# Eight masks between the projections, a later scaling of the query weights, and first products on ones

### What is the reference?

```python
h = relu(layernorm(x))
q, k, v = (h @ W.T + b, split into 4 heads, for Wq, Wk, Wv)
s = clip(q @ k.T / sqrt(64), -10, 10)       # by chunks of 256 keys
s = where(adj == 0, -10, s)
ctx = sum over chunks of softmax(s) @ v     # softmax inside each chunk
x = x + layernorm(ctx @ Wo.T + bo + h) * gamma + beta
# second layer
h = relu(layernorm(x)); Wh = h @ W          # 4 heads
e = leaky_relu(ei + ej); e = where(adj > 0, e, -9e15)
x = x + elu(softmax(e) @ Wh)
```

### Which lines change?

Eight masks instead of four are made between the projections, some of them between a block's key copy and its value copy. The masks left for the passes stand at other chunks: 4, 4, 4, 3, 5, 3 and 1 in the first seven passes where there were 6, 4, 5, 3, 4, 3 and 3. The scaling of the query weights stands behind the moments of the second block. TensorE's ten first products read a tile of ones, written first of all on VectorE, instead of the identity, and TensorE waits for the identity behind them and no longer for the first moments.

```diff
-FIRST_MASKS = 4
-FIRST_BOUNDS = (0, 1, 3, 4, 4)
-MASKS = ((2, 0, 1, 1, 0, 1, 0, 1), (0, 1, 0, 1, 0, 1, 0, 1), (1, 1, 0, 1, 0, 1, 0, 1),
-         (0, 1, 0, 0, 0, 1, 0, 1), (0, 1, 0, 1, 0, 1, 0, 1), (0, 1, 0, 0, 0, 1, 0, 1), (0, 1, 1, 1, 0, 0, 0, 0))
+FIRST_MASKS = 8
+AFTER_K = ((), (2, 3), (5,), (7,))
+AFTER_V = ((0, 1), (4,), (6,), ())
+MASKS = ((0, 1, 0, 1, 0, 1, 0, 1), (0, 1, 0, 1, 0, 1, 0, 1), (0, 1, 0, 1, 0, 1, 0, 1),
+         (0, 1, 0, 0, 0, 1, 0, 1), (1, 1, 0, 1, 0, 1, 0, 1), (0, 1, 0, 0, 0, 1, 0, 1), (0, 1, 0, 0, 0, 0, 0, 0))
...
         @block.tensor
         def _(pe):
-            pe.wait_ge(ident_in, 16)
...
-            pe.wait_ge(x_var, 2)
-            keep_busy(pe, held, ps_n[:, 1, :], 10)
+            pe.wait_ge(ones_set, 1)
+            for _ in range(10):
+                pe.matmul(ps_n[:, 1, 0:P], held.ones[:, :], held.ones[:, :], start=True, stop=True)
+            pe.wait_ge(ident_in, 16)
             turn_h(0)
...
+            dve.memset(held.ones[:, :], 1.0).then_inc(ones_set, 1)
             dve.memset(eps[:, :], EPS).then_inc(lim_set, 1)
-            dve.memset(held.ones[:, :], 1.0).then_inc(ones_set, 1)
             dve.memset(held.lift[:, :], LIFT).then_inc(lim_set, 1)
             moments_x(0, 2, x0_in[0])
             moments_x(2, TI, x0_in[1])
-            dve.wait_ge(wq_in, 16)
-            dve.tensor_scalar(wqT[:, :, :], wqT[:, :, :], DH ** -0.5 / SPAN, None, ALU.mult).then_inc(wq_scaled, 1)
             dve.wait_ge(x_nb, 2)
...
             moments_x(1 * TI, 2 * TI, x_in[1])
+            dve.wait_ge(wq_in, 16)
+            dve.tensor_scalar(wqT[:, :, :], wqT[:, :, :], DH ** -0.5 / SPAN, None, ALU.mult).then_inc(wq_scaled, 1)
...
             for b in range(NI):
                 save_k(b)
+                for g in AFTER_K[b]:
+                    mask(g)
                 save_v(b)
-                for g in first_masks(b):
+                for g in AFTER_V[b]:
                     mask(g)
```

More of the change, by code:

```diff
@@ L249, in masks_through @@
         return FIRST_MASKS + sum(len(masks_of(k)) for k in range(step + 1))
-    def first_masks(b):
-        return range(FIRST_BOUNDS[b], FIRST_BOUNDS[b + 1]) if b >= 0 else ()
     def due(what, it, c):
```

### What does the profiler show before the change?

How to read it: one execution, slowest core, us unless ns; L and a number is a source line. 1 busy time by engine, 2 the same in 40 slices (tenths; PEclk the granted TensorE clock), 3 DMA queues, 4 the chain that set the end, 5 groups by cost and what they waited for, 6 DMA issues and landing times. The chain is left out here.

```text
span 599.9 us, 11630 instructions; the slowest of 8 cores (595.3 to 599.9 us)
## 1 busy us (share of the span) xinstructions
PE 558.3 (93%) x4594; PEld 223.6 (37%) x4594; DVE 489.2 (82%) x629; ACT 286.4 (48%) x546; POOL 290.8 (48%) x194
## 2 busy tenths in 40 slices
PE   3999999999999889997989997997999999999995
PEld 2563333333343324443333433674222333333331
DVE  4547898999977898777798676564999999999974
ACT  2434556655655757654666655446951261201202
POOL 1203387886988698686798786630000400400401
PEclk9999999999999999999999998999999999999998
DMA  8621322224220123210132001813800020030001
GB/s 216 165 75 35 107 71 76 59 71 123 72 66 24 37 86 109 68 39 20 36 126 69 1 1 28 140 37 95 137 1 1 3 61 11 2 69 3 19 19 36
DMA packets 37878, 36.18 MB, mean 60 GB/s; under 512 B 19504, under 2 KB 27568, under 8 KB 37824
## 3 DMA queue, kind: packets, MB, share of 16 engines
q1 hardware_dynamic: 37824, 35.43, 22.7%
HBM read 29.36 MB, written 4.23 MB: 56 GB/s over the span
## 5 line engine op out<-in xcount | busy, mean ns | idle before, releaser
L1082 POOL TENSOR_TENSOR pair_sum<-ex 128x1024 f32<-128x1024 f32 x62 | 146.6, 2377 | 90.6 <-DVE m L680 49.1
L700 DVE SCALAR_TENSOR_TENSOR ex<-ps_s,mask_log 128x1024 f32<-128x1024 f32 x128 | 154.7, 1210 | 40.3 <-PE ps_s L460 37.1
L924 ACT ACTIVATE ex<-ex 128x1024 f32<-128x1024 f32 x128 | 135.3, 1057 | 109.0 <-DVE ex L700 108.7
L460 PE MATMUL ps_s<-qT,kT 64*128 64x512 f32 x512 | 130.4, 624 | 2.3 <-DVE ex L700 1.8
L1324 PE MATMUL ps_n<-pr,hT 128*32 128x512 f32 x1024 | 122.6, 597 | 1.2 <-DVE pr L1401 1.2
L475 PE MATMUL ps_n<-ex,vt 128*32 128x512 f32 x1024 | 123.2, 599 | 0.5 <-ACT num L932 0.5
L1401 DVE SCALAR_TENSOR_TENSOR pr<-rho,tau,m 128x2048 f32<-128x2048 f32 x48 | 112.3, 2394 | 0.0
L1563 POOL TENSOR_TENSOR fill<-whall,einv 128x512 f32<-128x512 f32 x8 | 20.4, 2564 | 157.7 <-DVE einv L1420 157.7
L460 PEld LDWEIGHTS ps_s<-qT,kT 64*128 64x128 f32 x512 | 43.9, 187 | 65.3 <-issue 52.1
L1335 PE MATMUL ps_d<-pr,vrep 128*32 128x512 f32 x480 | 61.6, 592 | 0.0
L475 PEld LDWEIGHTS ps_n<-ex,vt 128*32 128x32 f32 x1024 | 26.8, 109 | 87.5 <-issue 71.7
(11 more groups left out here) (157 smaller groups left out, 551.9 us busy)
## 6 DMA issues: line engine op xcount, KB each, us to landing
adjt<-in_adjT SPq DMA_DIRECT2D x32, 512.0 KB, 4.0
kT<-s_er SPq DMA_DIRECT2D x1, 2048.0 KB, 16.8
xo<-s_x SPq DMA_DIRECT2D x4, 512.0 KB, 10.7
out<-eb SPq DMA_DIRECT2D x8, 256.0 KB, 2.6
ctx<-chunks SPq DMA_DIRECT2D x14, 128.0 KB, 2.3
ex<-in_x SPq DMA_DIRECT2D x3, 512.0 KB, 9.2
xin<-in_x SPq DMA_DIRECT2D x3, 512.0 KB, 5.5
s_x<-y SPq DMA_DIRECT2D x3, 512.0 KB, 3.8
```

Of the source, the lines that this page charges most:

```text
L460: mm = pe.matmul(ps_s[:, t, h, :], kT[half(h), it % 2, jt * P:(jt + 1) * P], qT[half(h), it % 2, :], start=True, stop=True)
L700: dve.scalar_tensor_tensor(out=ex[:, g % EXS, t, :, :], in0=ps_s[:, t, :, :], scalar=-LIM / SPAN, in1=mask_log[:, it // KC % 2, c * TPC + ...
L924: nc.scalar.activation(e, e, ACT.Exp, scale=SPAN).then_inc(probs, 1)
L1082: nc.gpsimd.tensor_tensor(pair_sum[:, u % PSS], ex[:, 2 * G % EXS, k], ex[:, (2 * G + 1) % EXS, k], ALU.add).then_inc(summed, 1)
```

### How long did it take before?

| what | value |
|---|---|
| median of 3 runs | 602.43 us (600.94 to 622.49) |
| profiled execution, its own time | 601.64 us |
| its span on the slowest core | 599.9 us |
| TensorE busy | 558.3 us (93%) |
| VectorE busy | 489.2 us (82%) |
| ScalarE busy | 286.4 us (48%) |
| GpSimd busy | 290.8 us (48%) |
| VectorE and TensorE busy from 8 to 16 us | 3.50 and 5.29 us |
| VectorE and TensorE busy from 40 to 50 us | 4.74 and 9.68 us |

### What was predicted before the run?

The prediction took TensorE as nearly full from the key products to the last value copy, and waiting for numerators in the loop. It summed 602.4 - 2.5 (start) + 0.5 (late copy) - 1.5 (loop) = 598.9 us, range 596.5 to 601.3.

### What happened to the run time?

New time over old: 1.036, so slower.

| | before | after |
|---|---|---|
| median of 6 runs each | 601.67 us (599.53 to 622.49) | 622.51 us (621.31 to 624.57) |
| ratio after to before | | 1.036, 95% interval 1.031 to 1.041 |
| profiled execution, its span | 601.64, 599.9 us | 621.31, 619.4 us |

A forecast was written before the change was run, and what follows sets the result against it.

The forecast's parts named there:

- One more in the fifth: Attention loop, fifth pass: one more mask on VectorE, expected to bring one TensorE wait for scaled numerators, mean 1.3 us.
- The way to the slower side that the prediction named: Projection stage: late adjacency loads hold VectorE before key and value copies, losing more than was won; 605 us.
- 0.5 us had been charged: End of the projections: masks 6 and 7 ahead of the last key and value copies make the last value copy late, 0.5 us.
- Start 2.5 us earlier: Start: tiles normalised from 8.1 instead of 10.91 us, 2.8 us off TensorE's path, less 0.3 us: gain 2.5 us.
- took off only 0.3 us: Start: second block's inputs and key bias come no earlier, but TensorE needs them only after its first products; 0.3 us off.
- Products on ones cost nothing: Start: the new products run before any data is there, cost nothing and free TensorE for the first transposes.
- 1.5 us in the passes from fewer masks: Attention loop: four masks fewer on VectorE; one or two TensorE waits go and one comes, gain 1.5 us.
- The chance of 0.02 for slower by over 2%: Whole kernel: chance 0.02 of slower by over 2%, beside 0.96 within 2% and 0.02 faster by over 2%.

### Why was the prediction wrong?

The main cause: one mask, put at the first chunk of the fifth pass, lengthened a wait of TensorE from 1.45 to 4.59 us; TensorE's granted clock fell there on every core, and when work resumed, a pair of cores in the profiled execution was granted 0.81 over the 154 us from 226 to 380, which cost them about 18 us (619.4 and 618.6 us where the mean of the other six is 601.5). With that mask alone moved elsewhere the changed kernel took 600.53 us instead of 622.51; with that mask alone put there the kernel before took 625.98 instead of 601.30.

- **"One more in the fifth" pass was priced as one wait of mean size, 1.3 us.** This step failed, and it decides the result. A mask is not added to a pass but at a point of VectorE's order: here ahead of a scaling that TensorE already waited for, so nearly all of it came on top of the wait, and beside GpSimd's additions it took 3.3 us, not 1.4. The wait grew by 3.1 us. A mask at the same point of the third pass, in the kernel before, took 3.0 us and left a wait of only 1.14, as TensorE had 3.7 us of products still to run when it began, against 0.5 here: the price is set by the place. Even on the six cores that kept their clock the spans are 5.2 us above those with the mask moved (601.5 against a mean of 596.3).
- **The way to the slower side that the prediction named was another**: adjacency loads that hold up the key and value copies, 605 us. In the profiled execution it happened on one core of eight: on core 3 VectorE waited 2.93 and 2.37 us for two adjacency tiles ahead of a value copy, and TensorE waited 2.48 us for that copy, where 0.5 us had been charged. That core took 603.0 us and did not set the time. On the other seven the last value copy still waited for TensorE (0.18 to 1.50 us), not for a mask.
- **Start 2.5 us earlier.** Missed. The key products did start 3.7 us earlier on core 0, but the path then ran into the load of the second block: moments at 13.10, behind 4.65 us of waiting for the load, where before they started at 12.08 with no wait. The prediction had said that the second block's inputs come no earlier, and took off only 0.3 us. The new gap (2.63 us) was followed by half clock on cores 0, 2 and 6, so that on core 0 eight transposes took 1.97 us for 1.04. Averaged over the eight cores the transposes of the second block start 1.0 us earlier (17.71 for 18.74); the half clock on these three and the late loads on core 3 took that back. The first scores start at 47.29 us on average before, 47.29 after and 47.16 with the one mask moved: nothing was gained.
- **Products on ones cost nothing.** Held: alone in the kernel before they gave a ratio of 1.0001 (0.9990 to 1.0013).
- **1.5 us in the passes from fewer masks.** Held in size once the one mask is moved: on core 7 from the first scores to those of the fifth pass 164.7 us (47.16 to 211.85) against 166.3 before (47.72 to 214.04), 1.6 us less. The kernel's ratio is then 0.9977 (0.9964 to 0.9989), about 1.4 us.
- **The chance of 0.02 for slower by over 2%** took every loss as a sum of waits. A wait can change the clock for what comes after; that kind of loss had no place in the sum.

That the idle and not the load of the other engines brings the fall is shown: with products put into the wait, the mask still in place and as slow, the clock stayed at 1.00 and the kernel took 605.47 us. The fill took away the idle and the fall together, so which of the two is needed for the 0.81 is open; so is why it meets one pair and not another, and what else can bring a lower clock. The kernel before also goes through a short fall: near 370 us, behind a wait of 2.29 us, five of its eight cores stand at half clock (core 0 at 0.50 from 372 to 374 us) and none goes on to 0.81, so not every fall brings it.

On the level, the Trainium skill, "TensorE: Matmul & The Clock Gate", Part 1, "Seeing it yourself", describes a peak-current limiter that takes a die to 13/16 of the clock when three of its cores run dense products and holds it while the load lasts. The level agrees with 0.81 here. The extent differs, and the measurement decides: cores 4 and 5 were taken while 6 and 7 of the same die went on at 0.99, and the same dense load in the kernel before, on eight cores, ran at 0.99. On core 4 the 0.81 lasted 159 us (227.5 to 386.4) and ended with TensorE still busy. That current is what is limited, no run here shows.

### What carries over to other kernels?

Before moving work of an engine off the critical path, look which wait of the critical engine stands right behind the new place: work put ahead of a release that is already waited for is paid in full, and at the duration it has beside its neighbours there, not at its mean. On a kernel that keeps TensorE full on all cores, a single longer idle can cost far more than its length; compare the granted clock of every core, stretch by stretch, as soon as a time moves by more than the waits explain. An earlier start is worth only what the next input's arrival allows.

### What did the runs show of the hardware that was not expected?

A third level of the granted clock, 0.81, beside full and half, on both cores of a pair at once and for over 150 us after one idle stretch of 4.6 us, while TensorE was busy 152.19 of 154 us. It did not set in with the return to work: core 4 had full clock from about 223 to 227.5 us first. A later wait of 1.71 us, at 290 us, did not end it; full clock came back on core 4 at 386.4 us, while TensorE was busy, and why is not shown. Two VectorE mask operations took 1.59 and 1.75 us beside GpSimd's additions, against 0.68 each where GpSimd stood still in the same trace.
